# Taking one diagonal block of an attention-gate kernel between the tiles of the first mirrored pair

### Which function is being tuned?

```python
def _L0_conv_ref(x, gamma, w1, b1, w2, b2):       # x: (4, 256, 64, 64) f32
    mu = jnp.mean(x, axis=1, keepdims=True)
    var = jnp.var(x, axis=1, keepdims=True)
    x_norm = (x - mu) * jax.lax.rsqrt(var + EPS)
    x_flat = x_norm.reshape(B, C, H * W)           # 256 channels, 4096 tokens
    correlation = jnp.einsum('bcn,bcm->bnm', x_flat, x_flat)
    attn = jax.nn.softmax(correlation, axis=-1)
    context = jnp.einsum('bcm,bnm->bcn', x_flat, attn).reshape(B, C, H, W)
    s = jnp.mean(context + x, axis=(2, 3))
    h = jax.nn.relu(s @ w1.T + b1)
    cw = jax.nn.sigmoid(h @ w2.T + b2)
    return x + gamma * (context * cw[:, :, None, None])
```

### Which lines change?

Own block 1's four diagonal tiles leave the last stage and alternate with the four tiles of the first pair; their products follow a table of their own (MIXED), and every later pair starts four steps later. The last stage, with three score banks, now begins with the last pair instead of block 1, so it still has twelve tiles. The mirrored scores of a diagonal block are stored packed (six squares of 128 columns), so that blocks 1 and 2 have a place that does not overlap the pairs' buffers; some waits are narrowed to the pair that they need.

```diff
+MIDDLE = 1
+MIXED = [3, 4, 5, 5, 6, 7, 8, 9]
...
     for p, (i, j) in enumerate(pairs):
+        if p == len(pairs) - 1:
+            own0 = len(tiles)
         for t in range(TPB):
             add("direct", i * TPB + t, j, t, True, t == 0, t == TPB - 1, pair=p)
+            if p == 0:
+                add("direct", MIDDLE * TPB + t, MIDDLE, t, True, t == 0, t == TPB - 1, acc=1)
         accs.append(j)
+        if p == 0:
+            accs.append(MIDDLE)
...
-    own0 = len(tiles)
     for i in range(QB):
-        if i in EARLY:
+        if i in EARLY or i == MIDDLE:
             continue
...
+    PAIR_AT = [PAIR0] + [PAIR0 + (p + 1) * TPB for p in range(1, PAIRS + 1)]
...
     for tile in by_v:
-        if tile.pair is None:
+        if PAIR0 <= tile.k < PAIR_AT[1]:
+            at_step.setdefault(PAIR0 + MIXED[tile.k - PAIR0], []).append(tile)
+        elif tile.pair is None:
             at_step.setdefault(tile.k + SHORT.get(tile.k, LAG), []).append(tile)
         else:
-            at_step.setdefault(PAIR0 + (tile.pair + 1) * TPB + tile.t // 2, []).append(tile)
+            at_step.setdefault(PAIR_AT[tile.pair + 1] + tile.t // 2, []).append(tile)
     for tile in flips:
-        at_step.setdefault(PAIR0 + (tile.pair + 1) * TPB + (TPB + tile.t) // 2, []).append(tile)
+        at_step.setdefault(PAIR_AT[tile.pair + 1] + (TPB + tile.t) // 2, []).append(tile)
...
-        s_mem = keep[:, 0:2 * TPB * BLK // KEEP_COLS, :].rearrange("p s n -> p (s n)").rearrange(
-            "p (u t n) -> p u t n", u=2, t=TPB)
-        s_early = weight[:, QB * BLK // 2:QB * BLK // 2 + TPB * BLK].rearrange("p (t n) -> p t n", t=TPB)
+        s_early = weight[:, QB * BLK // 2:QB * BLK // 2 + 2 * BLK]
+        s_mem = [keep[:, u * TPB:(u + 1) * TPB, :].rearrange("p s n -> p (s n)") for u in range(2)]
...
+        SUMMED = [1, 2, 5]
...
-            return s_early if tile.blk in EARLY else s_mem[:, LATE.index(tile.blk) % 2]
+            return s_early if tile.blk in EARLY else s_mem[0 if tile.blk == LATE[1] else 1]
+
+        def mirror_at(t):
+
+            return t * (TPB - 1) - t * (t - 1) // 2
...
-                if tile.blk == LATE[0] and tile.t == 0:
+                if tile.blk == LATE[1] and tile.t == 0:
                     act.wait_ge(fold_low, FOLDS)
-                if tile.blk == LATE[1] and tile.t == 0:
-                    for t in range(TPB):
-                        act.wait_ge(fold_across[t], 16 * PAIRS)
                 if tile.t < TPB - 1:
                     later = slice((tile.t + 1) * P, BLK)
-                    nc.scalar.copy(mirrored(tile)[:, tile.t, later], ps[:, tile.bank, later]).then_inc(copy_done, 1)
+                    to = mirrored(tile)[:, mirror_at(tile.t) * P:mirror_at(tile.t + 1) * P]
+                    nc.scalar.copy(to, ps[:, tile.bank, later]).then_inc(copy_done, 1)
...
-                dve.wait_ge(fold_exp, FOLDS)
+                dve.wait_ge(fold_exp, (turns[i][-1] + 1) * TPB)
...
-                if 0 <= k - OWN0 < ZF:
-                    fold_sums(k - OWN0)
+                for i in range(ZF):
+                    if k - OWN0 == SUMMED[i]:
+                        fold_sums(i)
...
-                    kept = [mirrored(tile)[:, u, :] for u in range(tile.t if tile.pair is None else 0)]
+                    at = [mirror_at(u) + tile.t - u - 1 for u in range(tile.t if tile.pair is None else 0)]
+                    kept = [mirrored(tile)[:, a * P:(a + 1) * P] for a in at]
...
-                pe.wait_ge(fold_exp, FOLDS)
+                pe.wait_ge(fold_exp, FOLDS - TPB)
```

More of the change, by code:

```diff
@@ L69, in tile_order, with add @@
     own0 = None
-    def add(kind, row, blk, t, pv=False, first=False, last=False, kept=(), taken=(), pair=None):
+    def add(kind, row, blk, t, pv=False, first=False, last=False, kept=(), taken=(), pair=None, acc=0):
         nonlocal v, o, cx
@@ L79, in add @@
         bank = k % RING if own0 is None else (k - own0) % (RING - 1)
-        tiles.append(Tile(k, kind, row, blk, t, v if pv else None, cx if pv else None, len(accs) if pv else None, first, last,
+        tiles.append(Tile(k, kind, row, blk, t, v if pv else None, cx if pv else None, len(accs) + acc if pv else None, first, last,
                           o if other else None, kept, taken, pair, bank, holds.get(bank)))
@@ L150, in attention_gate_kernel @@
     GROUPS = OTHERS // PER_GROUP
-    LATE = [i for i in range(QB) if i not in EARLY]
-    OWN0 = TILES - len(LATE) * TPB
+    LATE = [i for i in range(QB) if i not in EARLY and i != MIDDLE]
+    OWN0 = TILES - (len(LATE) + 1) * TPB
     accs_of = [[n for n, blk in enumerate(accs) if blk == b] for b in range(QB)]
@@ L162, in attention_gate_kernel @@
     turns = [[p for p in range(PAIRS) if pairs[p][0] == i] for i in range(QB)]
-    assert FOLDS == OWN0 - PAIR0
+    PAIR_AT = [PAIR0] + [PAIR0 + (p + 1) * TPB for p in range(1, PAIRS + 1)]
+    assert PAIR_AT[PAIRS - 1] == OWN0
     ZF = sum(1 for own in turns if own)
@@ L1156, in scores @@
                 if tile.kind == "other":
-                    kept = [keep[:, unit, :] for _, unit in tile.taken]
+                    kept = [keep[:, unit, tile.t * P:(tile.t + 1) * P] for _, unit in tile.taken]
                     copies = copied[tile.k - tile.o % PER_GROUP]
                 else:
-                    kept = [mirrored(tile)[:, u, :] for u in range(tile.t if tile.pair is None else 0)]
+                    at = [mirror_at(u) + tile.t - u - 1 for u in range(tile.t if tile.pair is None else 0)]
+                    kept = [mirrored(tile)[:, a * P:(a + 1) * P] for a in at]
                     copies = copied[tile.k]
@@ L1172, in scores @@
                 for i, scored in enumerate(kept):
-                    last = nc.tensor.transpose(ps[:, slot, i * P:(i + 1) * P], scored[:, tile.t * P:(tile.t + 1) * P], identf[:])
+                    last = nc.tensor.transpose(ps[:, slot, i * P:(i + 1) * P], scored, identf[:])
                 last.then_inc(s_ready, 1)
```

### What did one profiled run look like?

The page is one execution under the profiler, slowest core; times in us unless marked ns, Lnnn a source line. Parts: engine busy times, 40 slices in busy tenths (PEclk is TensorE's granted clock), DMA queues, the critical chain, the costliest instruction groups (busy, mean ns, idle before and its releaser), DMA issues.

```text
span 418.1 us, 6729 instructions; the slowest of 8 cores (415.1 to 418.1 us)
## 1 busy us (share of the span) xinstructions
PE 391.0 (94%) x2114; PEld 190.2 (46%) x2114; DVE 344.3 (82%) x596; ACT 280.2 (67%) x634; POOL 107.6 (26%) x158
## 2 busy tenths in 40 slices
PE   5998999999999999999999999948999999999990
PEld 0234445445445445455454545413444444566560
DVE  3959976788988989999999999992887887656985
ACT  3996687886877787877786868792656777334400
POOL 2844621221312222222222222221122122122000
PEclk9999999999999999999999999997999999999986
DMA  7865943344442535353535353697987878784206
GB/s 212 240 116 99 151 92 52 52 75 78 72 80 51 100 53 88 66 88 64 98 53 103 56 97 66 111 164 92 128 152 131 142 136 129 169 198 77 52 0 201
DMA packets 59605, 43.70 MB, mean 105 GB/s; under 512 B 44913, under 2 KB 45233, under 8 KB 59570
## 3 DMA queue, kind: packets, MB, share of 16 engines
q0 software_dynamic: 13392, 24.39, 35.1%
q1 hardware_dynamic: 46178, 18.89, 22.4%
HBM read 6.43 MB, written 2.10 MB: 20 GB/s over the span
## 4 chain that ended last, share of the span: by engine, by line
PE 68%; DVE 13%; ACT 7%; issue 7%; DMA 4%; ACTq 0%; DVEq 0%; POOLq 0%; SPq 0%
PE ps L1167 30%; PE ps L1192 22%; PE ps L1209 8%; PE ps L1105 4%; DVE cacc L936 3%; DVE weight L956 3%; ACT e_ring L757 2%; DVE t_ring L899 2%; PE ps L1173 2%; DMA keep<-keep 2%; ACT store L711 1%; ACT eh_ring L752 1%; DVE store L1096 1%; DVE el_ring L907 1%; DMA zsum<-e_ring 1%
## 5 line engine op out<-in xcount | busy, mean ns | idle before, releaser
L601 POOL DMA_DIRECT2D zsum<-e_ring x93 | 80.8, 873 | 260.1 <-ACT e_ring L757 244.1
L899 DVE SCALAR_TENSOR_TENSOR t_ring<-ps,shift 128x512 f32<-128x512 f32 x104 | 71.5, 687 | 49.3 <-PE ps L1167 39.8
L752 ACT ACTIVATE eh_ring<-t_ring 128x512 f16<-128x512 f32 x104 | 65.4, 629 | 64.5 <-DVE t_ring L899 47.4
L711 ACT ACTIVATE store<-ps,nbias 128x512 f32<-128x512 f32 x128 | 86.5, 678 | 30.0 <-DVE weight L956 28.9
L1167 PE MATMUL ps<-xh 128*128 128x512 f16 (+3 forms) x288 | 104.7, 364 | 2.0 <-ACT store L711 1.5
L1167 PE MATMUL ps<-xh,xl 128*128 128x512 f16 (+3 forms) x288 | 104.7, 364 | 0.0
L1167 PE MATMUL ps<-xl,xh 128*128 128x512 f16 (+3 forms) x288 | 104.7, 364 | 0.0
L956 DVE SCALAR_TENSOR_TENSOR weight<-store,rz_row,weight 128x512 f32<-128x512 f32 x120 | 89.5, 746 | 0.8
L1192 PE MATMUL ps<-eh_ring,xTh 128*128 128x512 f16 x208 | 79.3, 381 | 1.7 <-DVE el_ring L907 1.7
L1192 PE MATMUL ps<-el_ring,xTh 128*128 128x512 f16 x208 | 79.1, 380 | 0.0
L1192 PE MATMUL ps<-eh_ring,xTl 128*128 128x512 f16 x208 | 79.1, 380 | 0.0
(11 more groups left out here) (124 smaller groups left out, 343.0 us busy)
## 6 DMA issues: line engine op xcount, KB each, us to landing
zsum<-e_ring POOLq DMA_DIRECT2D x93, 256.0 KB, 3.4
store<-xt SPq DMA_DIRECT2D x8, 512.0 KB, 9.7
store<-xq SPq DMA_DIRECT2D x4, 512.0 KB, 8.5
out<-store SPq DMA_DIRECT2D x7, 256.0 KB, 3.1
keep<-keep SPq DMA_TRANSPOSE x24, 3.8
out<-store SPq DMA_DIRECT2D x2, 128.0 KB, 1.9
xh<-xTh SPq DMA_TRANSPOSE x8, 3.2
xl<-xTl SPq DMA_TRANSPOSE x6, 3.2
```

What stands on the lines that cost most here:

```text
L601: nc.gpsimd.dma_start(zsum[:, z_copy[v], cols(tile.blk)], e_ring[:, v % E_SLOTS, :], accum_op=ALU.add).then_inc(z_added[v % E_SLOTS], 16)
L711: nc.scalar.activation(store[:, tile.o % EXP_SLOTS, :], ps[:, tile.bank, :], ACT.Exp, bias=nbias[:, n:n + 1], scale=float(2.0 ** (-2 * XS) ...
L752: nc.scalar.activation(eh_ring[:, v % RING, :], t_ring[:, v % EXPONENTS, :], ACT.Exp).then_inc(eh_done, 1)
L899: nc.vector.scalar_tensor_tensor(t_ring[:, tile.v % EXPONENTS, :], ps[:, tile.bank, :], float(2.0 ** (-2 * XS)), shift[:, cols(tile.blk)], ...
```

### What were the times without the change?

| what | us |
|---|---|
| time, median of 3 runs | 420.36 (420.07 to 444.93) |
| the profiled execution's own time | 419.88 |
| its span (slowest of 8 cores; all 415.1 to 418.1) | 418.1 |
| TensorE matmul busy | 391.0 (94%) |
| VectorE busy | 344.3 (82%) |
| ScalarE busy | 280.2 (67%) |

### Did it help?

Change in run time: -1.2%.

The changed kernel takes 414.68 us (median; 414.09 to 414.90) against 420.22 us before: a ratio of 0.9877, 95% interval 0.985 to 0.9904. That is 5.5 us less, inside the range of 411 to 418 us; a gain of under 2% counts as the same time. The mean of the eight cores' spans in the profiled executions fell from 416.55 to 410.84 us, 5.7 us.

What follows compares the result with a forecast made beforehand. TensorE was taken to set the pace except in one hole behind the first pair's tiles. Hole 8.6 less 1.5 remaining and 0.3 last-stage loss gives 6.8 us: 420.4 - 6.8 = 413.6 us, range 411 to 418.

Steps and rivals of the forecast that it cites:

- The main cause: Behind the first pair's tiles: TensorE idles for remainders and transposes, then runs slower; filling this hole was worth 8.6 us.
- How the wait would close: First pair: eight units of 1.3 us, some 10.4 us, instead of five, against 9 to 10 us for VectorE, ScalarE and transposition.
- 0.5 us of loss on the last stage: Last stage: no gain and perhaps 0.5 us lost, as loads of x start behind the last pair's transposes; 0.3 counted.
- The term for the hole: Behind the first pair's tiles: 1.3 us for remainders, 5.4 for transposes, 1.9 for slower products, 8.6 us together.
- The other two parts: In the first pair's hole: 1.3 us waiting for fp16 remainders, and 1.9 us more for the twelve products behind it.
- The rest that stays: After the change, 1 to 2 us remain: diagonal mirrored parts wait for ScalarE's copies, products follow scores by two steps.
- The rival that was named: Last stage: the last pair's mirrored products wait, an 8.6 us hole, about 424 us in all; no separate chance given.
- The 2 us for late row sums: Last stage, in the slower case of about 424 us: 2 us more on top of the 8.6 us hole.

### Why was the prediction right, and where single terms were off?

The forecast was 413.6 us, 6.8 us less than before; measured were 414.68 us, 5.5 us less, in the direction and the range given.

**The main cause is as forecast.** Before, TensorE stood idle behind the first pair's score tiles, waiting for the DMA transposes that the mirrored products need: 5.4 us on the slowest core, 3.4 to 5.8 on the eight, 4.7 on average. It came back with a lower clock: over the first twelve mirrored products the granted clock was 0.50 to 0.67 by core, where 1.00 and 0.50 are its two levels. The change puts block 1's scores and products between that pair's tiles. After it no core waits for a transposition, and the granted clock from 270 to 290 us is 1.00 instead of 0.83. With the same tiles but block 1 ahead of the pair, so that nothing of it lies between the pair and its mirrored products, the kernel took 423.65 us with waits of 2.4 to 5.9 us for the transposes. With block 1 behind the pair that wait was gone too.

**How the wait would close was reckoned wrongly.** The prediction counted TensorE's work between the scores of the pair's last tile and the first mirrored product in units (one tile's scores or products, 1.3 us): some five before, eight after. Against these 10.4 us it set 9 to 10 us for VectorE, ScalarE and the transposition, which no row of before shows. The timeline of before has seven units there, not five, and with the waits on remainders TensorE was occupied for 10.7 us on the cores' average; after the change it is 10.4 us. So hardly more work lies there. What shrank is the time from those scores' end to the landing of the last transposition: 15.2 us before, 7.8 after. VectorE finishes the tile's mirrored remainder 4.2 us after its scores instead of 8.5, and the last transposition, asked for 4.4 us behind the one before it instead of 2.5, lands after 3.6 us instead of 6.6 (all means of the eight cores). So in this kernel the alternation closed the wait by shortening the chain. That the wait still vanished as forecast was in part luck: the cover hardly grew, and the chain, for which the prediction had one length, became half as long. With block 1 behind the pair it was the other way: the chain stayed at 13.2 us, and 22.3 us of TensorE's time covered it. The last transposition of the slowest core, before in the chain of waits (start, us, what), then after among the DMA issues from 281 to 285 us (count, us to landing):

```profile
275.83 7.32 DMA keep<-keep
```

```profile
keep<-keep SPq DMA_TRANSPOSE x1, 3.6
```

**The storage and the last stage give nothing.** With the packed storage and the narrowed waits alone the kernel took 419.88 us, ratio 0.9989 (0.997 to 1.0007). From the first mirrored product to the last product, the cores whose clock holds until then take 109.3 us after the change, and 118.6 us in the kernel before with its hole filled by useless matmuls. The 9.3 us between them are what block 1's own scores and products take (about 9.2 us by their lengths in the trace after), which now lie further ahead. The prediction had put 0.5 us of loss on the last stage, for the later loads of x, and counted 0.3; no wait for those loads appears in the trace after. A loss of that size is there, but for another reason: near the end the clock falls on six of the eight cores instead of five, on one of them for longer, which costs 1.3 us on the cores' average instead of 0.9. One execution of each does not show that the new order causes it.

**The term for the hole was sized on the slowest core.** The prediction took 5.4 us of waiting for transposes from that core. All cores lose their hole, but their mean was 4.7 us, and what the slowest core was slow by is not gained in full when another core becomes the slowest: core 0 went from 418.1 to 412.0 us, but now core 3 is last with 412.7. The other two parts held: 1.3 us of waits on remainders, and 1.9 us of clock, for which 22 useless matmuls in the hole gave 2.05 us. By the cores' means the hole was worth 4.7 + 1.3 + 2.05 = 8.0 us instead of 8.6.

**The rest that stays was sized rightly, but partly with the wrong cause.** Forecast: 1 to 2 us, for waits on ScalarE's copies of mirrored scores and for products close behind their scores. Measured, on every core: 0.6 us on a remainder, as forecast, but 1.1 us on VectorE's additions to the context sums, which free the accumulator banks; no matmul waited on a copy there. 8.0 - 1.7 = 6.3 us, less the 0.4 us by which the clock near the end costs more, is close to the 6.0 us by which the first-to-last-product time shrank on the eight cores' average.

**The start took some of it back.** In the profiled execution after the change the slowest core waited 7.3 us for its first block of x, where the slowest core of before waited 4.7; on the average of the cores the first product came 0.6 us later. Other kernels with an unchanged start show the same scatter (first product at 29.5 to 33.3 us by core), so it is no effect of the reordering. The first line is of before, the second of after:

```profile
PE ps L1105 <- DMA store<-xt: 4.7, 1, 4.7
```

```profile
PE ps L1118 <- DMA store<-xt: 7.3, 1, 7.3
```

**The rival that was named did not come.** A hole in the last stage, 424 us, would have shown as a wait of the last pair's mirrored products for their transposes; in the two stretches of 10 us from 360 to 380 us TensorE is busy 10.00 and 9.92 us. The 2 us for late row sums in that figure rest on no row.

**One thing the prediction did not see** is what else the alternation does. With block 1's four tiles in one row behind the pair the kernel took 416.73 us, 2 us more than with them alternating: no transposition was waited for, but block 1's own tiles waited 3.0 to 3.1 us for ScalarE's copies, and on four of eight cores the clock fell again.

### What carries over to other kernels?

When an engine waits once for a long chain of other engines, look for independent work that stands later in the list and put it between the producer and the consumer: it must be free of waits of its own at that place, or the hole moves into it. Look at both sides of the wait: work in between can cover the chain, as with block 1 behind the pair (22.3 us over 13.2), or space its steps so that the chain itself gets shorter, as with block 1 alternating (15.2 us to 7.8). Price an idle stretch of TensorE as the wait and, behind it, the matmuls that run at the lower clock, and take the wait from all cores: the metric goes by the slowest, and the next one takes its place. In this kernel tiles that feed one another were better placed alternately with tiles that do not.

### What did the runs show of the hardware?

Useless matmuls made the kernel faster. Behind the hole, at a granted clock of 0.50, twelve mirrored products took up to 5.28 us instead of the 2.59 us at 1.00; with the hole filled by 22 useless matmuls the clock was kept, and the kernel gained 0.22% (0.06% to 0.38%). The Trainium skill, page "TensorE: Matmul & The Clock Gate", section "Loop structure matters more than you think", gives a wait for a DMA ahead of a matmul as a case in which the clock drops. The trace of before agrees, with 5.4 us of waiting and twelve products in 4.52 us behind it.

The same wait does not cost the same everywhere. With block 1 behind the pair every core waited 3.0 to 3.1 us, and the four cores on which the clock fell reached the first mirrored product 1.4 to 2.9 us later than the others. With block 1 ahead of the pair the two cores that waited 2.4 and 2.5 us for transposes kept a clock of 1.00, and the six that waited 4.8 to 5.9 us did not.

The clock also fell where no single wait was long. At the end of the kernel, behind the last score tiles, it fell to 0.50 on five of eight cores before the change, though no wait of TensorE there was longer than 0.6 us; they lost 1.5 us (24.1 instead of 22.6 us from the first small-sum matmul to the last product). After the change six of eight did (25.4 instead of 23.9, one 27.0).

Transposes issued close together on one queue landed later, with other DMAs running beside them in each of these kernels. Before, the first pair's four were issued 2.5, 3.6 and 2.5 us apart and landed 3.4, 5.8, 3.9 and 6.6 us after their issue (means of the cores). With block 1 ahead of the pair, all 2.5 us apart, it was 4.0, 5.3, 6.4 and 9.3 us. With block 1 alternating, 5.5, 4.4 and 4.4 us apart, the last three took 3.1 to 3.6 us.
